# A causal mask moved from TensorE into VectorE's maxima, with a new order of work

## What was changed

- The late units lose their masking matmul. VectorE's maximum for them is now two fused operations (`tensor_tensor_reduce`), one for each head: each adds a 128x256 mask (zeros, then -1e30 above the diagonal) to 256 scores, writes the sum back over the scores and hands out the maximum. The mask in `pack` has 256 columns instead of 512; early units keep the masking matmul.
- The one-row matmuls (`ones(0)`) run before the eight warming fills, and the constant that they read is set first.
- Of the nine transfers of the first stack SyncE issues five and ScalarE four; before, six and three.
- The order of the calls on TensorE, ScalarE, VectorE, GpSimd and SyncE is new in many places. The parts at the start are in the diff below; later, b units stand earlier against a units of the next sequence.

```diff
@@ constants
+LOWEST = -3e38
-    ("above", G * P), ...
+    ("above", T), ...
@@ sync: key_rows(b, hp)
                 for n, (row, part) in enumerate(((ROWS_HI, 2), (ROWS_LO, 2), (ROWS_MID, 3))):
+                    if b == 0 and n == 2:
+                        return
@@ sync: order
             shift_rows(0)
-            shift_rows(1)
             query_rows(0)
             key_rows(0, 0)
+            shift_rows(1)
             query_rows(1)
             key_rows(1, 0)
             key_rows(1, 1)
             maxima_rows(0, 0)
+            shift_rows(2)
             maxima_rows(0, 1)
-            shift_rows(2)
@@ tensor: a_unit(b, c, n), late units
-                    first = mm(bank_[:, :], q_st[b][:, 2 * c + n - 1, P:T], k_st[b % NK][:, 2 * c + n - 1, :, :],
-                               start=True, stop=False)
-                    own = bank_[:, :].rearrange("p (g t x) -> p g t x", g=2, t=NT)[:, :, 1, :]
-                    last = mm(own, ident_b[:, :], above_b[:, 0:2 * P].rearrange("p (g x) -> p g x", g=2),
-                              start=False, stop=True)
+                    first = last = mm(bank_[:, :], q_st[b][:, 2 * c + n - 1, P:T], k_st[b % NK][:, 2 * c + n - 1, :, :],
+                                      start=True, stop=True)
@@ tensor: order, the start
+            ones(0)
             warm_up()
-            ones(0)
...
             values(0)
+            lin_scores(1)
             lin_keys(1)
-            lin_scores(1)
+            lin_denominators(1)
             inputs(1)
-            lin_denominators(1)
             lin_output(1, 0)
             queries_keys(1)
             lin_output(1, 1)
-            value_bias_turned()
-            value_bias_out()
+            fill(2)
             a_unit(0, 0, 0)
             a_unit(0, 0, 1)
+            values(1)
             a_unit(0, 0, 2)
             a_unit(0, 1, 0)
+            value_bias_turned()
             a_unit(0, 1, 1)
-            values(1)
...
@@ tensor: order, the end
+            context_turned(3)
+            fill_tail(2)
+            output(3)
             experts(2, 2)
-            context_turned(3)
             experts(2, 3)
-            output(3)
-            fill_tail(11)
+            fill_tail(2)
             x1_turned(3)
-            fill_tail(2)
+            fill_tail(3)
             logits(3)
-            fill_tail(3)
+            fill_tail(7)
@@ scalar: key_rows
-            def key_rows(b, hp):
+            def key_rows(b):
...
-                for n, (row, part) in enumerate(((ROWS_HI, 2), (ROWS_LO, 2), (ROWS_MID, 3))):
+                for n, (hp, row, part) in enumerate(((1, ROWS_HI, 2), (1, ROWS_LO, 2), (0, ROWS_MID, 3), (1, ROWS_MID, 3))):
@@ vector: constants
+                vec.memset(ones_b[:, :], 1.0).then_inc(one_set.sem, 1)
                 vec.memset(ones_r[:, :].bitcast(F32), 1.0).then_inc(consts_set.sem, 1)
-                vec.memset(ones_b[:, :], 1.0).then_inc(one_set.sem, 1)
@@ vector: maxima
+            def masked_maximum(dst, scores, cols):
+
+                return vec.tensor_tensor_reduce(scores, scores, cut["above"][:, T - cols:T], 1.0, LOWEST,
+                                                ALU.add, ALU.max, dst)
+
             def maxima(b, slot):
...
-                else:
-                    dst = by_pair[:, 2 * (c % 2) + n - 1, :]
-                    src = query_bank(b, slot)[:, :].rearrange("p (s x) -> p s x", s=2)
-                vec.tensor_reduce(dst, src, AX.X, ALU.max)._wait_ge(
-                    a_ready.sem, a_ready.at(b, slot + 1)).then_inc(a_used.sem, 1)
+                    vec.tensor_reduce(dst, src, AX.X, ALU.max)._wait_ge(
+                        a_ready.sem, a_ready.at(b, slot + 1)).then_inc(a_used.sem, 1)
+                    return
+                for s in range(2):
+                    last = masked_maximum(by_pair[:, 2 * (c % 2) + n - 1, s:s + 1],
+                                          query_bank(b, slot)[:, s * T:(s + 1) * T], T)
+                    if s == 0:
+                        last._wait_ge(a_ready.sem, a_ready.at(b, slot + 1))
+                last.then_inc(a_used.sem, 1)
@@ vector: order, first sequences
             low_parts(1)
-            lin_residual(3)
             maxima(0, 0)
...
             maxima(0, 9)
+            lin_residual(3)
+            norm0(2)
             maxima(0, 10)
-            norm0(2)
             maxima(0, 11)
@@ gpsimd: order, the start
-            query_constants(1)
             value_constants()
             key_constants(0)
+            key_constants(1)
+            query_constants(1)
+            rotary(1)
+            query_constants(2)
+            query_constants(3)
+            key_constants(2)
             bias_constants()
-            key_constants(1)
-            rotary(1)
-            key_constants(2)
             rotary(2)
-            query_constants(2)
```

More of the change, by code:

```diff
@@ L858, in _ @@
             a_unit(0, 3, 0)
+            value_bias_out()
             a_unit(0, 3, 1)
@@ L861, in _ @@
             a_unit(1, 0, 0)
-            a_unit(1, 0, 1)
             b_unit(0, 0, 0)
             b_unit(0, 0, 1)
+            b_unit(0, 0, 2)
+            a_unit(1, 0, 1)
+            b_unit(0, 1, 0)
             maxima_turned(0, 1)
             a_unit(1, 0, 2)
+            b_unit(0, 1, 1)
+            inputs(2)
+            b_unit(0, 1, 2)
             a_unit(1, 1, 0)
             a_unit(1, 1, 1)
-            inputs(2)
-            b_unit(0, 0, 2)
+            queries_keys(2)
+            b_unit(0, 2, 0)
@@ L871, in _ @@
+            weighted(0, 0)
+            weighted(0, 1)
+            b_unit(0, 2, 1)
             a_unit(1, 1, 2)
[L872 to L875, removed]
             a_unit(1, 2, 0)
-            weighted(0, 0)
+            values(2)
+            b_unit(0, 2, 2)
             a_unit(1, 2, 1)
[L879 to L883, removed]
@@ L884, in _ @@
-            b_unit(0, 2, 2)
             b_unit(0, 3, 0)
             maxima_turned(1, 0)
+            a_unit(1, 2, 2)
+            b_unit(0, 3, 1)
+            b_unit(0, 3, 2)
             a_unit(1, 3, 0)
             a_unit(1, 3, 1)
-            b_unit(0, 3, 1)
-            b_unit(0, 3, 2)
             weighted(0, 2)
             a_unit(1, 3, 2)
+            weighted(0, 3)
             a_unit(2, 0, 0)
-            weighted(0, 3)
+            a_unit(2, 0, 1)
             maxima_turned(1, 1)
-            a_unit(2, 0, 1)
@@ L897, in _ @@
-            a_unit(2, 0, 2)
+            b_unit(1, 0, 0)
             by_token(0, 0)
             by_token(0, 1)
-            b_unit(1, 0, 0)
             b_unit(1, 0, 1)
+            b_unit(1, 0, 2)
+            a_unit(2, 0, 2)
+            context_turned(0)
+            b_unit(1, 1, 0)
+            a_unit(2, 1, 0)
             inputs(3)
-            a_unit(2, 1, 0)
-            b_unit(1, 0, 2)
-            context_turned(0)
+            b_unit(1, 1, 1)
+            output(0)
+            b_unit(1, 1, 2)
@@ L906, in _ @@
             a_unit(2, 1, 1)
             queries_keys(3)
-            output(0)
-            b_unit(1, 1, 0)
+            b_unit(1, 2, 0)
+            b_unit(1, 2, 1)
+            a_unit(2, 1, 2)
             weighted(1, 0)
[L911 to L918, removed]
+            weighted(1, 1)
             b_unit(1, 2, 2)
@@ L920, in _ @@
             b_unit(1, 3, 0)
-            weighted(1, 1)
+            a_unit(2, 2, 0)
+            values(3)
+            x1_turned(0)
             b_unit(1, 3, 1)
-            x1_turned(0)
+            b_unit(1, 3, 2)
             maxima_turned(2, 0)
+            a_unit(2, 2, 1)
             a_unit(2, 2, 2)
-            b_unit(1, 3, 2)
+            logits(0)
+            weighted(1, 2)
             a_unit(2, 3, 0)
             a_unit(2, 3, 1)
+            weighted(1, 3)
             a_unit(2, 3, 2)
+            b_unit(2, 0, 0)
@@ L930, in _ @@
             a_unit(3, 0, 0)
-            weighted(1, 2)
-            weighted(1, 3)
             a_unit(3, 0, 1)
-            logits(0)
-            maxima_turned(2, 1)
-            b_unit(2, 0, 0)
             b_unit(2, 0, 1)
-            experts(0, 0)
             b_unit(2, 0, 2)
-            b_unit(2, 1, 0)
             by_token(1, 0)
             by_token(1, 1)
+            b_unit(2, 1, 0)
             b_unit(2, 1, 1)
+            a_unit(3, 0, 2)
+            a_unit(3, 1, 0)
+            maxima_turned(2, 1)
@@ L944, in _ @@
+            weighted(2, 0)
+            a_unit(3, 1, 1)
+            experts(0, 0)
+            context_turned(1)
+            a_unit(3, 1, 2)
+            a_unit(3, 2, 0)
             b_unit(2, 1, 2)
-            a_unit(3, 0, 2)
-            context_turned(1)
             b_unit(2, 2, 0)
-            a_unit(3, 1, 0)
             output(1)
+            experts(0, 1)
+            a_unit(3, 2, 1)
             b_unit(2, 2, 1)
-            weighted(2, 0)
-            experts(0, 1)
+            maxima_turned(3, 0)
@@ L953, in _ @@
             b_unit(2, 2, 2)
             weighted(2, 1)
+            experts(0, 2)
```

(239 more changed lines are left out.)

12 lines of the change are left out of this document (6 added, 6 removed).

## The program it belongs to

```python
# 1: causal linear attention with one head of 64, then a layernorm
q, k = phi(x @ W_q), phi(x @ W_k)            # phi = elu + 1
o = cumulative(k v) . q / max(cumulative(k) . q, 1e-6)
x = layernorm(x + o @ W_o)
# 2: causal softmax attention, 16 heads of 8, with rotary q and k
q_in = rope(x); q = q_in @ Wq.T + bq; k = q_in @ Wk.T + bk; v = x @ Wv.T + bv
scores = where(causal, q . k / sqrt(8), -inf)
x1 = layernorm(x + softmax(scores) @ v @ out_proj.T + b) * ln1_w + ln1_b
# 3: mixture of 8 experts, the top two by gate
gates = softmax(x1 @ gate_w.T + gate_b)
x2 = layernorm(x1 + sum over top 2 of gate * (x1 @ expert_w.T + expert_b)) * ln2_w + ln2_b
# 4
out = layernorm(x + x2)
```

## Where the time went without the edit

| what | value |
|---|---|
| time, median of 3 | 127.02 us (126.78 to 128.07) |
| the profiled execution's own time | 126.82 us |
| its span | 125.3 us (cores 124.0 to 125.3) |
| busy PE (matmul) | 108.9 us, 87% |
| busy DVE | 91.4 us, 73% |
| busy ACT | 69.0 us, 55% |
| busy POOL | 69.8 us, 56% |

### Its profile

The page is one execution under the profiler, slowest core; times in us unless marked ns, Lnnn a source line. Parts: engine busy times, 40 slices in busy tenths (PEclk is TensorE's granted clock), DMA queues, the critical chain, the costliest instruction groups (busy, mean ns, idle before and its releaser), DMA issues.

```text
span 125.3 us, 2736 instructions; the slowest of 8 cores (124.0 to 125.3 us)
## 1 busy us (share of the span) xinstructions
PE 108.9 (87%) x879; PEld 81.7 (65%) x889; DVE 91.4 (73%) x303; ACT 69.0 (55%) x178; POOL 69.8 (56%) x79
## 2 busy tenths in 40 slices
PE   4997996989999999999999999999599899869200
PEld 1346575856568685878768987878488679439100
DVE  5354894599999644948786774969873589888981
ACT  4041351722059399478746848562988977742050
POOL 7999309900195939875753425489369954424000
PEclk9999999999999999999999999999999999999965
DMA  2999916443000530005300000000000001010002
GB/s 57 257 271 270 308 56 147 112 131 100 23 5 12 147 100 7 10 0 158 85 14 7 1 0 0 5 5 0 0 8 3 0 0 47 0 44 0 0 0 84
DMA packets 6032, 7.75 MB, mean 62 GB/s; under 512 B 657, under 2 KB 4865, under 8 KB 6018
## 3 DMA queue, kind: packets, MB, share of 16 engines
q1 hardware_dynamic: 5802, 7.38, 21.9%
q10 hardware_dynamic: 216, 0.20, 0.6%
HBM read 3.79 MB, written 0.52 MB: 34 GB/s over the span
## 4 chain that ended last, share of the span: by engine, by line
PE 54%; DVE 23%; POOL 11%; issue 6%; ACT 3%; DVEq 0%; POOLq 0%; ACTq 0%
DVE mx L1482 7%; PE bank L818 6%; PE bank L742 5%; PE bank L717 5%; PE bank L723 4%; PE bank L511 4%; PE bank L677 3%; PE bank L816 3%; PE bank L543 3%; DVE x_in L1576 3%; PE bank L674 2%; POOL rot_t L1884 2%; PE bank L746 2%; PE bank L579 2%; POOL q_in L1888 2%
## 5 line engine op out<-in xcount | busy, mean ns | idle before, releaser
L1482 DVE TENSOR_REDUCE mx<-bank 128x2 f32<-128x512 f32 (+1 forms) x48 | 30.5, 683 | 8.3 <-PE bank L680 5.0
L1132 ACT ACTIVATE shared<-bank 128x512 f32<-128x512 f32 x48 | 27.2, 598 | 11.3 <-PE bank L717 7.7
L1869 POOL TENSOR_SCALAR_AFFINE_SELECT shared<-shared 128x1024 f32<-128x1024 f32 x16 | 17.6, 1106 | 16.1 <-ACT shared L1132 16.1
L818 PE MATMUL bank<-w_hl,x_hl 128*128 128x256 f32 x96 | 15.6, 281 | 0.0
L677 PE MATMUL bank<-k_st,q_st 128*128 128x512 f32 x32 | 14.1, 459 | 0.0
L717 PE MATMUL bank<-q_st,k_st 128*128 128x256 f32 x64 | 14.1, 317 | 0.0
L818 PEld LDWEIGHTS bank<-w_hl,x_hl 128*128 128x128 f32 x96 | 13.6, 189 | 0.0
L1048 ACT ACTIVATE ve<-mv,eps_t 128x2 f32<-128x2 f32 x16 | 4.7, 295 | 13.9 <-DVE mv L1406 13.8
L742 PE MATMUL bank<-shared,v_aug 128*32 128x256 f32 x128 | 10.5, 391 | 0.0
L1848 POOL MEMSET k_st<- 128x4096 f32 x3 | 10.5, 3513 | 0.0
L816 PE MATMUL bank<-eb_st,ones_r 128*128 128x256 f32 x32 | 9.7, 304 | 0.7 <-POOL x_hl L1926 0.4
(11 more groups left out here) (151 smaller groups left out, 235.9 us busy)
## 6 DMA issues: line engine op xcount, KB each, us to landing
q_st<-hl SPq DMA_DIRECT2D x12, 128.0 KB
k_st<-hl SPq DMA_DIRECT2D x21, 64.0 KB
pack<-params SPq DMA_DIRECT2D x1, 716.0 KB, 11.3
pack<-params SPq DMA_DIRECT2D x1, 513.0 KB, 7.3
x_in<-x SPq DMA_DIRECT2D x2, 256.0 KB, 7.8
pack<-params SPq DMA_DIRECT2D x1, 512.0 KB, 11.8
out<-u_lin SPq DMA_DIRECT2D x4, 128.0 KB, 1.9
pack<-params SPq DMA_DIRECT2D x1, 449.0 KB, 9.4
```

The costliest lines, as they stand in the source:

```text
L818: last = mm(dst, x1_hl[b % 2][:, part, t * P:(t + 1) * P], w_hl[:, w_part, cols], start=False, stop=(part, w_part) == (0, 1))
L1132: run(dst, src, ACT.Exp, scale=SCALE)._wait_ge(b_ready.sem, b_ready.at(s, slot + 1)).then_inc(b_used.sem, 1)
L1482: vec.tensor_reduce(dst, src, AX.X, ALU.max)._wait_ge(a_ready.sem, a_ready.at(b, slot + 1)).then_inc(a_used.sem, 1)
L1869: gp.affine_select(out=blocks, in_=blocks, compare_op=ALU.is_ge, fill=0.0, base=0, pattern=[[0, 2 * G], [1, P]], channel_multiplier=-1)._w ...
```

## Timing with the edit

New time over old: 0.9859, so faster.

The changed kernel takes 125.46 us (124.77 to 125.54) against 127.04 us: ratio 0.9859, 95% interval 0.9818 to 0.9900. The forecast was 125.4 us.

What follows compares the result with a forecast made beforehand. TensorE was taken to bound the kernel from about 37 to 110 us, VectorE just before, a chain of short VectorE steps the tail. Terms: -0.7 + 1.3 - 2.9 + 0.7 = -1.6 us, giving 125.4 us, range 123.0 to 129.0 us.

Steps and rivals of the forecast that it cites:

- The masking matmuls taken off TensorE: TensorE-bound stretch, about 37 to 110 us: 24 of the 32 removed matmuls save 0.12 us each, -2.9 us.
- score banks that come free later: Later sequences: VectorE's added work fits, but +0.7 us is charged for banks that come free later.
- The fused maxima: VectorE's late units: two fused operations take 0.76 us a unit against 0.60, 5 us more VectorE work in all.
- The way to 129 us: Slower case: handing out the maximum costs a separate step, 1.08 us a unit, VectorE starves TensorE; about 129 us.
- The first sequence: First sequence's maxima on VectorE, in the open: eight units at +0.16 us each, +1.3 us.
- The start: Before the first maxima: a residual moved behind the tenth, bias matmuls out of the way, split transfers; -0.7 us.
- The middle: First sequence's slower maxima, removed masking matmuls and later-freed banks taken together: +1.3 - 2.9 + 0.7 us.
- The tail and the warm-up: Tail: short VectorE steps whose work stays the same; swapping one-row matmuls and warm-up leaves their sum, 0.

## Review

### Why the time came out as predicted while steps of it were wrong

**The main cause of the gain is the new order of the calls, which the prediction gave next to nothing.** The kernel before with only the new orders took 123.72 us (0.9747, 0.9704 to 0.9790), 3.2 us less than 126.96 us on the same chip. The changed kernel took 125.46 us, because the fourth transfer on ScalarE's queue gives some 1.5 us back. The moved mask gains nothing: it costs about 0.3 us.

*The masking matmuls taken off TensorE: predicted -2.9 us for 24 of them, in a stretch said to be bound by TensorE, and +0.7 us for score banks that come free later. This is the step that failed most.* With the mask as the only difference, in the new orders, TensorE's busy time in that stretch fell by 1.5 us, half of the 2.9, and the stretch by 0.4 us (75.6 to 75.2 us): TensorE's idle time grew from 1.9 to 3.0 us. Over the whole kernel its busy time fell by 2.0 us (108.2 to 106.2), and the time didn't fall: 125.11 us with the mask put back, ratio 0.9870 (0.9805 to 0.9935), against 125.46 us, 0.9859 (0.9818 to 0.9900). So each matmul was sized at twice what it took, and a busy share of 10 in 10 was read as "each matmul removed shortens the kernel". On the kernel before, in its old orders, the moved mask alone made it 1.2% slower (ratio 1.0084 to 1.0156), 128.69 us.

*The fused maxima: predicted 0.76 us a unit (one bank, two heads with 256 keys each) and 5 us more VectorE work, right.* The chain shows 0.38 to 0.39 us from one fused operation to the next, 0.77 us a unit, and VectorE's busy time rose by 4.6 us (91.2 to 95.8). The way to 129 us that the prediction named, a separate step for handing out the maximum, exists in the trace as 64 reads of 140 ns, but the next operation overlaps them. The 128.69 us of the mask alone is near that number by another way: on seven of its eight cores the way from the first maxima to the last sequence's first weighted expert sum grew by 0.6 to 1.5 us, and on the slowest core, whose clock fell to half behind a stop of 1.93 us, by 3.0 us.

*The first sequence, predicted +1.3 us: right in the old orders, about half in the new ones.* In the old orders the mask lengthened the way from the first maxima to the turning (TensorE's transpose) of the first sequence's last ones from 7.8 to 9.0 us: +1.2 us. In the new orders it went from 9.1 to 9.8 us, +0.7 us.

*The start: predicted -0.7 us, it was +1.2 us.* The prediction counted the transfers split five and four among the gains; they are the loss. The first maxima began at 27.9 instead of 26.7 us on the core that sets the time. The fourth transfer on ScalarE's queue held back the copy that TensorE waited for next (22.12 us; 21.62 us with three). TensorE stood still for 1.11 us, its granted clock then fell to 0.50, and on that core the stretch from 22 to 28 us ran partly at 1.2 GHz. Two other cores had the same stop and kept their clock; from its end to the first maxima they took 3.6 us instead of 5.0, so most of the loss is the clock. With the transfers six and three the stop was 0.33 us, the clock stayed at 1.00 on all cores, the first maxima began at 26.4 us and the kernel took 123.94 us. So in the full change the split costs 1.5 us. With the new orders alone the first maxima began at 26.3 us on the slowest core; these 0.4 us are less than the cores of one execution differ by (25.0 to 26.3 us there, 25.5 to 26.7 us before), so a gain from the order of the calls at the start isn't shown.

*The middle: predicted -0.9 us in all (+1.3 - 2.9 + 0.7), it was -2.7 us from the first maxima to the last sequence's first weighted expert sum.* The new orders gave -3.0 us of it (87.7 to 84.7 us, on every core within 0.2 us) and the mask +0.3 us. The old order let TensorE stand still for 1.44 us near 88 us, waiting for VectorE, and had two groups of the third sequence's experts ahead of the last sequence's output. With the new orders alone its last maxima are turned at 83.4 instead of 89.9 us and its x1 is turned at 105.2 instead of 110.2 us; the first sequence's experts begin at 69.9 instead of 67.5 us, behind attention work of later sequences. Of the 5.0 us, 1.6 are given back before the last sequence's expert sums start (111.0 instead of 114.4 us): VectorE then has other sequences' work in between. How much of the 3.0 us belongs to which move isn't shown.

*The tail and the warm-up: predicted no change.* From the start of the last sequence's expert sums to the last computing instruction both kernels take 8.7 us. With the warm-up put first again the changed kernel took 125.26 us (0.9805 to 0.9878), which is no difference that these runs can tell; the sum of one-row matmuls and fills is the same in both orders.

That the sum hit the time is luck: the start came out 1.9 us worse and the middle 1.8 us better than forecast, and the two cancel.

The gain doesn't come from either of two places that were moved by themselves. With VectorE's last maxima and context steps put ahead of the first sequence's total, as in the new order, the kernel took 130.94 us, 3.1% more: ScalarE waited 3.7 us at an inverse root for moments that now came later, with exponentials behind it, and TensorE stopped for 2.1 us. With ScalarE's root moved behind two exponentials as well it took 130.23 us: TensorE stopped for 2.3 us at the next place. The Trainium skill, "PSUM — Partial Sum Buffer", section "Engine vs sequencer instructions", says that the queues of ScalarE, VectorE and GpSimd are strictly first in, first out; the trace agrees with it here, by that 3.7 us wait with exponentials behind it.

### What to carry to other kernels

An engine that shows 10 of 10 busy is not proof that work taken from it shortens the kernel by as much: take the work away alone and time it, above all when another engine gets more of it. Here 1.5 us less busy time shortened its stretch by 0.4 us. Compare marks inside the kernel as well as times: between two marks the eight cores agreed within 0.2 us here, while the start and a lost clock moved whole executions by 1 us. In a kernel of hand-ordered queues the order can be worth more than the work (3.0 us in the middle here, while giving 32 matmuls' work to VectorE gained nothing), and a call moved on one engine can move a stop to the next place and make it longer. Before adding a transfer to the queue of an engine that also computes, look at what stands behind it and who waits for that.

### What the runs showed of the hardware that was not expected

- A fused add-and-maximum on 128x256 f32 from a PSUM bank and SBUF shows 448 ns and an accumulator read of 140 ns, and repeats every 0.38 us; a plain maximum over 128x512 repeated every 0.60 us.
- Stops of TensorE came ahead of a fall of its granted clock to half, and the length of the stop alone didn't decide it. Near 22 us, behind stops of 1.1 us on four cores, it fell on two of the four in the changed kernel, on one with the mask put back and on two with the warm-up first; behind 0.33 to 0.6 us it fell on none. Near 88 us it fell on none of eight cores behind 1.44 us (the kernel before), on one of eight behind 1.93 us (the mask moved alone) and on all eight behind 2.1 and 2.3 us (the two runs with VectorE's last maxima moved). The slowest core sets the time.
- The first twelve projections, the same instructions on every core, took 1.5 to 2.3 us on the eight cores of the kernel before and 1.5 to 2.7 us on those of the changed one. The cores on which they ended late were the ones with late first maxima: before the change they ended at 6.7 to 7.9 us, and the maxima started at 25.5 to 26.7 us, in nearly the same order of cores.
